# Routing and sending to the experts inside the state-space stage, into a fixed region per expert

### Which function is being tuned?

```python
# state-space layer: per batch, 256 channels x 16 states
dA  = exp(dt[..., None] * A);  dBu = (dt * u)[..., None] * Bm[:, :, None, :]
h_t = dA_t * h_{t-1} + dBu_t            # scan over the 256 positions
y   = einsum('blds,bls->bld', h, Cm) + u * D;  y = y * silu(z)
x   = _layernorm(x + (x_norm_in + y @ out_proj_w.T))
# experts
logits = -dist2(x, keys) + x @ rw.T + rb                  # 16 per token
topv, topi = jax.lax.top_k(logits, 4);  w = softmax(topv)
hidden = gelu(einsum('bld,efd->blef', x, w1) + b1, approximate=False)
exp_out = einsum('blef,edf->bled', hidden, w2) + b2
fused  = sum(w[..., None] * take_along_axis(exp_out, topi[..., None], axis=2), axis=2)
x = _layernorm(x + fused)
```

### What does the change do?

Each pair of batches (four token tiles, one round) is routed while the next pair is in the state-space stage, and sent in the pair after that. An expert has a region of 8192 rows (64 tiles) of its own in `gathered`, so that a row's place needs only the counts so far (`mask_sum`). The two last rounds are routed and sent behind the stage. TensorE sums the tile list (`experts_pe`), and the loop over tiles reads each tile's row in `gathered` into a register (`load_slots`). `gathered` grows from 272 to 1040 tiles; it is cleared partly in the attention loop. The normalised rows go to `x_tok` by DMA rather than by a GpSimd copy, and the residual sum stays in PSUM (`out_ps`) where it was in SBUF (`y_mam`).

```diff
+REGION = TOKENS
+REGION_TILES = REGION // P
+ALL_TILES = EXPERTS * REGION_TILES + EXPERTS
+RT = 4
+ROUTE = 18
...
-        gathered = nc.dram_tensor("gathered", (SLOT_TILES * P, ROW), F32, kind="Internal").ap()
+        gathered = nc.dram_tensor("gathered", (ALL_TILES * P, ROW), F32, kind="Internal").ap()
...
+        def mamba_pairs(eng, body):
+            body(0, False, False, False, False)
+            body(1, True, True, False, False)
+            with eng.Fori(2, LAST) as p:
+                body(p, True, True, True, False)
+            body(LAST, True, True, True, True)
...
-            for i in range(SLOT_TILES // CLEAR):
+            EACH = 4
+            early = ALL_TILES // CLEAR - EACH * (BATCH - 2)
+            for i in range(early):
                 sp.dma_start(g_v[i], zeros).then_inc(cleared, 16)
...
+                    for i in range(EACH):
+                        sp.dma_start(g_v[bass.ds(EACH * b + early + i, 1)].rearrange("o p t w -> p (o t) w"), zeros
+                                     ).then_inc(cleared, 16)
...
+            def store_x3(b):
+                wait_apart(sp, x3_done, TPB * (b + 1))
+                sp.dma_start(x_tok[:, bass.ds(TPB * b, TPB), :], x3).then_inc(x3_stored, 16)
+
+            def fill_x(r):
+                if not (isinstance(r, int) and r == 0):
+                    wait_apart(sp, sent, PER_PAIR * r)
+                wait_apart(sp, x3_stored, 16 * (2 * r + 2))
+                sp.dma_start(pay[:, :, 0:D], x_tok[:, bass.ds(RT * r, RT), :]).then_inc(pay_x, 16)
+
+            def mamba_sp(p, has_prev, routes, sends, last):
+                if sends:
+                    fill_x(p - 2)
+                if has_prev:
+                    store_x3(2 * p - 1)
+                broadcast_bc(p, 1, not has_prev)
+                store_x3(2 * p)
+                if not last:
+                    broadcast_bc(p + 1, 0, False)
+
+            broadcast_bc(0, 0, True)
+            mamba_pairs(sp, mamba_sp)
+            fill_x(LAST - 1)
+            store_x3(BATCH - 1)
             sp.wait_ge(x3t_free, BATCH)
...
+            sp.wait_ge(x3_stored, 16 * BATCH)
+            sp.dma_start(e_cst, r_v[:, TILES * TOP + EXPERTS:]).then_inc(e_loaded, 16)
+            fill_x(LAST)
             sp.dma_start(weights[:, :, 0:FF], t["L1_ffn_w1"].rearrange("e d f -> d e f")).then_inc(weights_loaded, 16)
...
+            sp.wait_ge(sent, PER_PAIR * (LAST + 1))
+            sp.wait_ge(slots_known, 1)
 
             def load_slots(p, first, last):
+                row = nc.values_load_multi_w_load_instructions(tile_row[0:1, bass.ds(QUAD * p, QUAD)], engines=[mybir.EngineType.SP],
+                                                               min_val=0, max_val=ALL_TILES - 1,
...
-                    src = slots_v[n] if first or last else slots_v[bass.ds(n, 1)].rearrange("o p w -> p (o w)")
-                    sp.dma_start(xg[i], src).then_inc(xg_loaded[i], 16)
+                    sp.dma_start(xg[i], slots_v[bass.ds(row[i], 1)].rearrange("o p w -> p (o w)")).then_inc(xg_loaded[i], 16)
...
+            def find_logits(r):
+                pe.wait_ge(x3t_free, 2 * r + 2)
+                for i in range(RT):
+                    last = nc.tensor.matmul(lg_ps[:, i, :], x3T[i // TPB][:, i % TPB * P:(i % TPB + 1) * P], router,
+                                            start=True, stop=True)
+                last.then_inc(lg_full, 1)
+
+            def find_ranks(r):
+                pe.wait_ge(route_step, ROUTE * r + 6)
+                nc.tensor.matmul(rank_ps, tri, mask, start=True, stop=False)
+                for i in range(RT - 1):
+                    n = RT - 1 - i
+                    nc.tensor.matmul(rank_ps[:, i + 1:, :], ones_c, mask[:, i:i + 1, :].to_broadcast([P, n, EXPERTS]),
+                                     start=False, stop=False)
+                nc.tensor.matmul(rank_ps, ones_c, mask_sum.unsqueeze(1).to_broadcast([P, RT, EXPERTS]),
+                                 start=False, stop=True).then_inc(rank_full, 1)
...
                 sum_states(b, j, 5)
+                if routes:
+                    pe.wait_ge(yg_done, HALF * b + 1)
+                    if j == 0:
+                        find_logits(r)
+                    else:
+                        find_ranks(r)
...
         def experts_pe(pe):
+            pe.wait_ge(route_step, ROUTE * LAST + 13)
+            pe.wait_ge(hc_done, SCANS * BATCH)
+            nc.tensor.matmul(count_ps[0:EXPERTS, :], mask_sum, ones_c[:, 0:2], start=True, stop=True).then_inc(tiles_full, 1)
+            pe.wait_ge(r_step, COUNTED)
+            nc.tensor.matmul(start_ps[0:EXPERTS, :], tri[0:EXPERTS, 0:EXPERTS], n_tiles[0:EXPERTS, :],
+                             start=True, stop=True).then_inc(tiles_full, 1)
...
-                nc.vector.scalar_tensor_tensor(y_mam, x_tok[:, bass.ds(TPB * b, TPB), :], 2.0, out_ps,
+                nc.vector.scalar_tensor_tensor(out_ps, x_tok[:, bass.ds(TPB * b, TPB), :], 2.0, out_ps,
                                                ALU.mult, ALU.add).then_inc(x3y_done, 1)
...
-                    nc.vector.tensor_scalar(x3[:, i, :], y_mam[:, i, :], mv[:, i, 0:1], rstd[:, i:i + 1],
+                    nc.vector.tensor_scalar(x3[:, i, :], out_ps[:, i, :], mv[:, i, 0:1], rstd[:, i:i + 1],
...
+            def take_largest(r):
+                wait_apart(dve, route_step, ROUTE * r + 4)
+                for i in range(RT):
+                    last = nc.vector.match_replace(found[:, i, :], top8[:, i, :], logits[:, i, :], TAKEN)
+                last.then_inc(route_step, 1)
...
+            def sort_slots(r):
+                dve.wait_ge(route_step, ROUTE * r + 12)
+                nc.vector.tensor_tensor(mask_sum, mask_sum, mask_new, ALU.add).then_inc(route_step, 1)
+                nc.vector.tensor_copy(slot1_all[:, bass.ds(RT * r, RT), :], slot1).then_inc(route_step, 1)
+                for i in range(RT):
+                    last = nc.vector.max(slots[:, i, :], slot1[:, i, :])
+                last.then_inc(route_step, 1)
+
+            def fill_rows(r):
+                dve.wait_ge(route_step, ROUTE * r + 15)
+                if not (isinstance(r, int) and r == 0):
+                    wait_apart(dve, sent, PER_PAIR * r)
+                nc.vector.tensor_copy(pay[:, :, D:D + TOP], slots[:, :, 0:TOP]).then_inc(route_step, 1)
+                nc.vector.tensor_copy(pay[:, :, D + TOP:], rows_c[:, bass.ds(RT * r, RT), :]).then_inc(route_step, 1)
+                nc.vector.tensor_scalar(pay_i, slots[:, :, 0:TOP], -1.0, None, ALU.add).then_inc(route_step, 1)
+
+            def batch(b, j, r, has_prev, has_next, routes, sends):
+                even, odd = routes and j == 0, routes and j == 1
                 scan(b, j, 0)
                 if has_prev:
                     gated(b - 1, 1 - j, 1)
+                if odd:
+                    take_largest(r)
                 times_c(b, j, 0)
                 if has_prev:
                     residual(b - 1)
+                if odd:
+                    find_mask(r)
                 scan(b, j, 1)
                 times_c(b, j, 1)
                 if has_prev:
                     normalise(b - 1)
+                if sends and j == 0:
+                    fill_rows(r - 1)
...
+                scan(b, j, 6)
+                times_c(b, j, 6)
+                if even:
+                    biased_logits(r)
+                if odd:
+                    store_slots(r)
+                scan(b, j, 7)
+                if even:
+                    largest(r)
+                if odd:
+                    sort_slots(r)
+                times_c(b, j, 7)
+                if even:
+                    below_largest(r)
...
+            def send_begin(r):
+                pool.wait_ge(pay_x, 16 * (r + 1))
+                wait_apart(pool, route_step, ROUTE * (r + 1))
+
+            def send(i, k):
+                nc.gpsimd.indirect_dma_start(gathered, bass.IndirectOffsetOnAxis(pay_i[:, i, k:k + 1], 0), pay[:, i, :], None,
+                                             bounds_check=ALL_TILES * P - 1, oob_is_err=False).then_inc(sent, 16)
...
+            def batch(b, j, r, has_prev, has_next, sends):
                 inputs(b, j, 3)
                 inputs(b, j, 4)
                 if has_prev:
                     pool.wait_ge(k_var, TPB * b)
                     rsqrt(pool, TPB, k_eps, b, k_rstd)
+                if sends and j == 1:
+                    send(2, 0)
+                    send(2, 1)
                 inputs(b, j, 5)
-                if has_prev:
-                    store_x3(b - 1)
+                if sends:
+                    if j == 0:
+                        send_begin(r)
+                    send(2 * j, 2)
+                    send(2 * j, 3)
                 inputs(b, j, 6)
+                if sends:
+                    send(2 * j + 1, 0)
+                    send(2 * j + 1, 1)
                 if has_next:
                     log_rest(b + 1)
+                if sends:
```

(239 more changed lines are left out.)

159 lines of the change are left out of this document (75 added, 84 removed).

### Where does the old version spend its time?

The page is one execution under the profiler, slowest core; times in us unless marked ns, Lnnn a source line. Parts: engine busy times, 40 slices in busy tenths (PEclk is TensorE's granted clock), DMA queues, the critical chain, the costliest instruction groups (busy, mean ns, idle before and its releaser), DMA issues.

```text
span 3717.4 us, 62844 instructions
## 1 busy us (share of the span) xinstructions
PE 2746.6 (74%) x17595; PEld 2173.1 (58%) x17690; DVE 2425.9 (65%) x4820; ACT 1873.8 (50%) x4665; POOL 1779.3 (48%) x1536
## 2 busy tenths in 40 slices
PE   5898898898899999577777777776300049999960
PEld 3566666666688888455555555554300049999960
DVE  2566656666424333499999999998500057777779
ACT  2566656666544444477777777774000025555530
POOL 1111211111235444478888887785177754444431
PEclk8899989999999999799999999998555579999985
DMA  9000000000000000233222333331311112222235
GB/s 277 22 6 4 4 4 6 4 4 3 1 1 0 0 0 0 102 137 136 122 121 122 136 136 136 136 132 67 96 55 53 54 55 63 63 64 63 64 95 166
DMA packets 148002, 252.12 MB, mean 68 GB/s; under 512 B 21056, under 2 KB 117324, under 8 KB 139633
## 3 DMA queue, kind: packets, MB, share of 16 engines
q1 hardware_dynamic: 131056, 216.87, 17.1%
q0 software_dynamic: 16896, 34.64, 2.8%
HBM read 192.66 MB, written 59.83 MB: 68 GB/s over the span
## 4 chain that ended last, share of the span: by engine, by line
DVE 22%; issue 14%; PE 13%; POOL 3%; DVEq 3%; ACT 2%; DMA 0%; POOLq 0%; SPq 0%; ACTq 0%
DVE ps L1387 13%; PE ps L902 5%; PE ps L911 5%; POOL gathered L1858 3%; DVEq L1571 2%; DVE arena L1397 2%; DVE arena L1579 1%; PE ps L814 1%; DVE arena L1428 1%; DVE arena L1645 1%; PE ps L823 1%; ACT ps L1126 1%; PE ps L879 1%; ACT L1117 1%; DVE arena L1650 0%
## 5 line engine op out<-in xcount | busy, mean ns | idle before, releaser
L814 PE MATMUL ps<-arena,cst 128*128 128x256 f32 x2048 | 540.7, 411 | 198.6 <-DVE arena L1397 198.5
L1789 POOL TENSOR_TENSOR arena<-arena 128x1024 f32<-128x1024 f32 x256 | 597.3, 2355 | 95.2 <-DVE ps L1387 87.9
L1181 ACT ACTIVATE arena<-ps,arena 128x128 f32<-128x128 f32 x1088 | 311.1, 369 | 642.3 <-PE ps L902 642.3
L1387 DVE TENSOR_TENSOR_SCAN ps<-ps,arena 128x1024 f32<-128x1024 f32 x256 | 585.7, 2288 | 7.6 <-POOL arena L1789 6.5
L814 PEld LDWEIGHTS ps<-arena,cst 128*128 128x128 f32 x2048 | 394.1, 201 | 329.6 <-DVE arena L1397 275.1
L1126 ACT ACTIVATE ps<-arena 128x255 f32<-128x255 f32 x1024 | 426.2, 462 | 0.8
L1868 POOL DMA_INDIRECT results<-arena x272 | 272.8, 1003 | 311.2 <-DVE arena L1603 186.4
L1685 POOL TENSOR_TENSOR qT<-arena 128x512 fp32r<-128x512 f32 x64 | 81.4, 1272 | 596.0 <-ACT arena L956 596.0
L962 ACT ACTIVATE arena<-ps,arena 128x128 f32<-128x128 f32 (+1 forms) x1024 | 347.4, 430 | 20.9 <-DVE arena L1223 20.9
L894 PE MATMUL ps<-cst,arena 128*128 128x128 f32 x272 | 74.6, 274 | 360.4 <-DMA arena<-gathered 360.4
L902 PE MATMUL ps<-arena 128*128 128x128 f32 x2176 | 294.1, 278 | 43.6 <-DVE arena L1579 38.5
(11 more groups left out here) (202 smaller groups left out, 5455.3 us busy)
## 6 DMA issues: line engine op xcount, KB each, us to landing
arena<-bc_rows SPq DMA_DIRECT2D x64, 2048.0 KB, 9.2
gathered<-arena SPq DMA_DIRECT2D x34, 544.0 KB, 7.7
arena<-gathered SPq DMA_DIRECT2D x272, 68.0 KB, 1.9
arena<-results SPq DMA_DIRECT2D x16, 1024.0 KB, 5.2
results<-arena POOLq DMA_INDIRECT x272
arena<-L_attn_x SPq DMA_DIRECT2D x32, 128.0 KB, 2.1
arena<-L_ffn_w SPq DMA_DIRECT2D x1, 4096.0 KB, 14.3
arena<-L_ffn_w SPq DMA_DIRECT2D x16, 256.0 KB, 5.1
```

Of the source, the lines that this page charges most:

```text
L814: last = nc.tensor.matmul(y_ps[h], ident, hc[q % RING_OUT][:, s, :], start=False, stop=quad == QUADS - 1 and s == SG - 1)
L1181: last_ = nc.scalar.activation(hid[i % 2][:, m, :], h_ps[i % 2][:, m, :], ACT.Gelu, bias=w_t[i][:, 2 * FF + m:2 * FF + m + 1])
L1387: nc.vector.tensor_tensor_scan(dA_ps[q % 2].rearrange("p s l -> p (s l)"), dA_ps[q % 2].rearrange("p s l -> p (s l)"), dBu[q % RING_IN].re ...
L1789: nc.gpsimd.tensor_tensor(dBu[q % RING_IN], b_all[j][:, SG * quad:SG * (quad + 1), :], du_s[:, h, :].unsqueeze(1).to_broadcast([P, SG, SEQ ...
```

### What were the times without the change?

| what | us |
|---|---|
| time, median of 3 (lowest, highest) | 3717.44 (3710.31, 3719.03) |
| profiled execution: its own time, its span | 3719.28, 3717.4 |
| VectorE busy in the span, GpSimd busy | 2425.9 (65%), 1779.3 (48%) |
| TensorE busy | 2746.6 (74%) |
| indirect sends to `gathered` (L1858), 256 | 249.0 busy, 133.1 idle before them |
| stretch 1450 to 2600: VectorE, GpSimd busy | 1034.62, 863.53 |
| stretch 2680 to 3060: VectorE, GpSimd busy | 73.23, 265.02 |
| granted TensorE clock, 2680 to 3060 and 3060 to 3500 | 0.55, 1.00 of full speed |
| the experts' weights (9.4 MB): DMA over 100 GB/s | about 2598 to 2637 |

### Faster or slower?

Faster: a run takes 5.9% less time than it did.

| | before | after |
|---|---|---|
| time, median (lowest, highest) | 3717.56 us (3710.31, 3719.03), 4 runs | 3498.89 us (3478.0, 3511.46), 4 runs |
| ratio, 95% interval | | 0.9408 (0.9382 to 0.9433) |
| profiled execution: time, span | 3719.28, 3717.4 us | 3478.0, 3476.2 us |
| first projection of the state-space stage starts | 1528.9 us | 1496.9 us |
| from there to the start of the last normalising | 1064.4 us | 1215.6 us |

The kernel is 5.9% faster. The profiled execution of after was the fastest of its four, 21 us under the median. The stretches of the table run from start to start in the two profiled executions, and their differences, -32.0, +151.2, -360.7, +0.6 and -0.3, make the 241.2 us between the two spans.

What follows compares the result with a forecast made beforehand. It took GpSimd to become the bound of the state-space stage, at 75.5 us a pair. From 3717 us, 355 removed behind the stage and 136 added in it gave 3498; forecast 3495 us, between 3420 and 3590.

Steps and rivals of the forecast that it cites:

- The stretch behind the stage shrinks by 355 us: Between the last output projection and first expert matmul: 430 us of routing and sends falls to a 75 us tail.
- GpSimd becomes the bound of the stage: State-space stage: 16 sends add 20.6 us to GpSimd per pair, making 73.9 us of work, 75.5 us a pair.
- The strongest way to a slower kernel: In the stage, a send holds GpSimd about 2.9 us; pair over 92 us, time 3740 us; chance of slower 0.04.
- 14 pairs at 9.5 us more: State-space stage: 14 pairs that route and send each lengthen from 66 to 75.5 us, 133 us.
- VectorE gets 5 us of routing a pair: State-space stage: MAX8, MATCH_REPLACE8 and some 17 small operations add 5 us a pair to VectorE, making 69 us.
- The larger clearing counts for nothing: Attention stage: the larger clearing runs where DMA is nearly idle and changes the time by nothing.
- The register loads for the tile rows count for nothing: Expert loop: the register loads fit between two tiles and change the time by nothing.

### Why was the prediction right in its sum, and where its terms were off?

The main cause of the gain is that 224 of 256 sends and 15 of 16 routing rounds left the stretch between the state-space stage and the experts: from the last normalising to the first expert matmul it took 427.0 us and takes 66.3. The main cost is that GpSimd, which forms the scan's inputs, now also issues 16 sends in every pair of batches, and has become the engine that sets the stage's pace: a pair went from 64.7 to 75.7 us. The routing on VectorE alone would have brought it to 72.0.

- *The stretch behind the stage shrinks by 355 us, to about 75: two rounds of sends, and weights that wait for the first of them.* It shrank by 360.7, to 66.3. The path was as forecast: 26 us from the last normalising until round 14 had landed, then the weights; the second round is sent while the weights load and does not end last.
- *GpSimd becomes the bound of the stage, at 73.9 us of work and 75.5 us a pair.* The bound was right; measured 75.7. With the routing on VectorE left out and the sends kept, the pair stayed at 75.3 us; with the sends left out and the routing kept it fell to 72.0. A send cost 1.03 us busy and about 0.3 between two, much as in the bare stretch before (0.97 and 0.3). The match to 0.2 us is in part luck: the 73.9 us take GpSimd's 54.1 us from 66 us of steady work, where a pair of 64.7 us had 52.4 (486.32 us in 600), so 72.2 by the same sum, and the wait on top was 3.5 us where 1.6 were allowed. The strongest way to a slower kernel, a send that holds GpSimd for 2.9 us, did not come; by its own terms it would have made 99.7 us a pair (54.1 - 0.8 + 16 x 2.9), not some 92.
- *14 pairs at 9.5 us more, 133 us.* This step failed in its base: the 66 us that I took for a pair before is the length of the window that I had asked for, not that of a pair. The pair took 64.7 us, so 11.0 us are added, 154 us in 14 pairs; the whole stage took 151.2 us more, where 136 were forecast.
- *VectorE gets 5 us of routing a pair, 69 us in all.* The term of the routing failed, without harm. The routing lines take 10.9 us a pair, because operations on 16 or 64 elements last 1 to 2 us where they wait for the end of a GpSimd operation. Against it stand what I had not counted, the residual sum in PSUM, which makes the normalising faster and in the kernel before, alone, is worth 22 us (interval 12 to 32), and the base, again 66 us for 64.7. So the total came out near: VectorE is busy 70.2 us of the 75.7. With the sends left out it is busy 67.7 us, but a pair still takes 72.0, as it also waits for other engines there.
- *The larger clearing counts for nothing.* Missed. The DMA engines, nearly idle in the rest of the attention stage, were at nine tenths in its first 93 us, where the 34 clearing transfers stood. The clearing is now 130 transfers, but only 10 stand at the start, and the input of the third batch no longer queues behind 34 of them: TensorE's wait of 24.6 us is gone. Spreading the 34 in the kernel before, alone, took off 22 us (interval 13 to 29).
- *The register loads for the tile rows count for nothing.* Right: the experts' first-layer matmuls span 570.4 us where they spanned 569.8.

With the measured terms the sum is 3717 - 361 + 151 - 22 + 4 (five loads for the routing now stand ahead of the stage's own, and the first projection starts 13.2 instead of 9.4 us after the MLP's last transpose) = 3489 us; measured 3498.89, with runs from 3478 to 3511. In the profiled execution, of 3478 us, the state-space stage starts 32 us earlier than before; the clearing and the five loads account for 18 of them, and the other 14 are not explained. The prediction's own sum was 3498 us and its forecast 3495, and that they fit so well owes something to luck: 15 us too little for the stage and 4 for its start stand against 22 not seen at the clearing and 6 behind the stage.

The Trainium skill, on the page SBUF — State Buffer, section Who interferes with whom, says that VectorE and GpSimd share a pair of SBUF ports which one instruction holds until it ends, and that an operation of VectorE with two SBUF inputs, or a copy or `tensor_scalar` in a fast mode, contends for it, but not one with at most one SBUF input otherwise. The trace agrees: the 64-element operation took 1.96 us with both inputs in SBUF and 0.22 us with one in PSUM, and the normalising 0.84 us in the mean from SBUF and 0.40 us from PSUM. What would have followed for the prediction is a dearer VectorE, no other bound.

### What carries over to other kernels?

When serial work is moved under a busy stage, sum it per engine and per turn of that stage, with the turn's length taken from one operation's repeats rather than from a chosen window; the engine with the largest sum sets the new pace, and here the two additions did not add up: 75.3 us with the sends alone, 72.0 with the routing alone, 75.7 with both. Small VectorE operations beside a GpSimd that is busy throughout should read one input from PSUM or be of a kind that was not lengthened here (the search for the largest, the reductions); their bare time is no estimate. Bulk transfers that nobody needs soon belong behind the small input that the next step waits for.

### What did the runs show of the hardware?

An indirect send among other GpSimd work costs hardly more than in a row of sends: 0.97 us busy alone, 1.03 us in the stage, 0.3 us between two. Small VectorE operations (16 or 64 elements) with two inputs in SBUF, and in places a copy or the normalising from SBUF, were shown as busy until a GpSimd `tensor_tensor` running beside them had ended (to within 0.1 us; up to 1.9 us for 16 elements, 2.0 for 64), with no idle time and no releaser in the profile. The same 64-element operation took 0.21 us where GpSimd was idle. MAX8, MATCH_REPLACE8 and the reductions beside them were not lengthened (0.16, 0.16 and 0.20 to 0.25 us). The granted clock of the attention stage differs between executions: in the stretch 830 to 960 us it was 1.00 in the profiled execution of before, 0.96 in that of after, and 0.85 in that of the kernel with the clearing spread. What sets it was not shown.
